# Second edge layer of a graph network: the one-hots of a chunk as eight tensor-with-number comparisons on VectorE

**Profile.** One profiled execution on the slowest core, in us unless ns is written; L12 is line 12 of the kernel. 1 busy time (PEld: TensorE's weight loads), 2 busy tenths in 40 slices (PEclk: granted clock), 3 DMA queues, 4 the chain that ended last, 5 costly groups with the idle time before them and its releaser, 6 DMA issues. The chain is left out here.

```text
span 6113.8 us, 102965 instructions
## 1 busy us (share of the span) xinstructions
PE 4642.6 (76%) x25343; PEld 3098.0 (51%) x25344; DVE 2616.5 (43%) x6122; ACT 1487.0 (24%) x2924; POOL 3171.5 (52%) x3357
## 2 busy tenths in 40 slices
PE   6555555555555558888888888888899999999998
PEld 3444444444444445555555555556544544444444
DVE  7666666666666644444444444444322310000000
ACT  5211111111111133333333333333211211111000
POOL 3677777777777757777777777776000000000000
PEclk9555555555555578888888888887799999999999
DMA  7333333323333334444444444443455456565564
GB/s 245 94 96 96 96 96 96 94 82 91 96 96 96 96 110 130 136 126 135 136 128 133 136 131 131 136 131 104 137 159 159 134 195 196 191 198 189 196 197 152
DMA packets 449084, 821.03 MB, mean 134 GB/s; under 512 B 235632, under 2 KB 259747, under 8 KB 432789
## 3 DMA queue, kind: packets, MB, share of 16 engines
q1 hardware_dynamic: 323438, 519.99, 26.1%
q0 software_dynamic: 111856, 215.78, 13.2%
q10 hardware_dynamic: 13696, 84.07, 3.7%
HBM read 702.73 MB, written 117.41 MB: 134 GB/s over the span
## 5 line engine op out<-in xcount | busy, mean ns | idle before, releaser
L1023 POOL DMA_INDIRECT parts<-scratch_table,parts x1604 | 1515.2, 945 | 550.1 <-issue 488.1
L1521 POOL DMA_INDIRECT parts<-scratch_table,parts x1604 | 1528.6, 953 | 497.4 <-issue 478.4
L190 PE MATMUL e_win<-parts 128*128 128x64 f32 x3232 | 783.4, 424 | 971.9 <-DMA parts<-scratch_table,parts 950.2
L190 PEld LDWEIGHTS e_win<-parts 128*128 128x128 f32 x3232 | 720.4, 328 | 1041.7 <-issue 969.7
L1906 PE MATMUL p3S<-ring,parts 128*128 128x512 bf16 (+1 forms) x5733 | 1179.0, 368 | 23.8 <-DMA ring<-scratch_counts 17.5
L1906 PEld LDWEIGHTS p3S<-ring,parts 128*128 128x128 bf16 x5733 | 543.9, 98 | 645.7 <-issue 32.5
L1638 DVE TENSOR_TENSOR parts<-e_p,parts 128x512 f32<-128x512 f32 x404 | 279.0, 691 | 1145.4 <-PE e_p L1574 846.0
L190 PEld LDWEIGHTS e_win<-e_onehot,e_msg 128*128 128x128 f32 x3232 | 476.2, 211 | 244.2 <-issue 216.2
L227 DVE TENSOR_SCALAR parts<-e_iota,dst_rel,weight 128x64 f32<-128x64 f32 x1616 | 443.3, 336 | 241.6 <-issue 240.9
L1554 PE MATMUL e_p<-h,we 64*128 64x512 f32 x808 | 282.8, 783 | 337.9 <-DMA h<-in_edge_T 329.5
L1561 PE MATMUL e_p<-parts,we 128*128 128x512 f32 x808 | 519.0, 730 | 1.8 <-DVE parts L1645 1.6
(11 more groups left out here) (264 smaller groups left out, 4258.6 us busy)
## 6 DMA issues: line engine op xcount, KB each, us to landing
ring<-scratch_counts SPq DMA_DIRECT2D x336, 896.0 KB, 4.6
h<-in_time_rows SPq DMA_DIRECT2D x101, 1024.0 KB
h<-in_edge_T SPq DMA_DIRECT2D x101, 512.0 KB, 4.1
parts<-scratch_table,parts POOLq DMA_INDIRECT x3208
scratch_table<-scratch_table SPq DMA_DIRECT2D x3072, 0.5 KB
scratch_counts<-h ACTq DMA_DIRECT2D x12, 3136.0 KB
scratch_counts<-type_mem ACTq DMA_DIRECT2D x12, 3136.0 KB
scratch_table<-type_mem SPq DMA_DIRECT2D x33, 512.0 KB, 2.8
```

Source lines behind the costliest of these rows:

```text
L190: last = nc.tensor.matmul(win[:, 0:W], rows[:, j, :], onehot[:, j, :], start=(j == 0), stop=(j == J - 1))
L1023: pool.indirect_dma_start(rows[:, half * NB + b, j, :], None, A["table0"], bass.IndirectOffsetOnAxis(ap=staged[:, half, b * J + j:b * J + ...
L1521: pool.indirect_dma_start(rows[:, half * NB + b, j, :], None, A["table1"], bass.IndirectOffsetOnAxis(ap=staged[:, half, b * J + j:b * J + ...
```

**Starting point.**

| what | value |
|---|---|
| median of 3 runs | 6113.23 us (6109.58 to 6116.74) |
| the profiled execution: its own time / its span | 6115.6 / 6113.8 us |
| TensorE matmul busy | 4642.6 us (76%) |
| VectorE busy | 2616.5 us (43%), 6122 instructions |
| ScalarE busy | 1487.0 us (24%) |
| GpSimd busy | 3171.5 us (52%) |
| mean granted TensorE clock | 0.774 |

**Reference program.**

```python
h = jnp.maximum(_layernorm(x, axis=-1), 0.0)
# second edge layer: x = x + _L1_gnn_ref(h, ...)
ef = jax.nn.relu(edge_attr @ We1 + be1) @ We2 + be2
tw = jax.nn.sigmoid(ts @ Wt + bt)
ef = ef * tw
row, col = (edge_index[0], edge_index[1])
combined = jnp.concatenate([x[row], ef], axis=1)
msg = jax.nn.relu(combined @ Wn1 + bn1) @ Wn2 + bn2
out = jax.ops.segment_sum(msg, col, num_segments=x.shape[0])
return out + x
```

**Modification.** Each of the two one-hots of a chunk was one operation of VectorE on 128 x (4 x width), comparing two tensors that are both read by broadcast. Now each is four operations, one a tile of 128 edges, that compare the row of column numbers with one number per partition (a column of `type_f` or `dst_rel`). The values are the same; the semaphores are incremented by the last of the four. The first edge layer (`open_weighted_window`) makes its one-hot with four such operations, which also multiply by a weight.

```diff
--- before.py
+++ after.py
@@ -1647,11 +1647,14 @@
                     if live(c - Z, edge):
 
                         k = (b - Z) % NB
-                        nc.vector.tensor_tensor(
-                            oh_type[:, k, :, :], iota_w[:, 0:TP].unsqueeze(1).to_broadcast([P, J, TP]),
-                            type_f[:, bass.ds((c - Z) * J, J)].unsqueeze(2).to_broadcast([P, J, TP]),
-                            ALU.is_equal).then_inc(s["types"], 1)
-                        open_window(s, c - Z, onehot[:, k, :, :])
+                        for j in range(J):
+                            last = nc.vector.tensor_scalar(oh_type[:, k, j, :], iota_w[:, 0:TP], type_f[:, bass.ds((c - Z) * J + j, 1)],
+                                                           None, ALU.is_equal)
+                        last.then_inc(s["types"], 1)
+                        for j in range(J):
+                            last = nc.vector.tensor_scalar(onehot[:, k, j, :], iota_w[:, :], dst_rel[:, bass.ds((c - Z) * J + j, 1)],
+                                                           None, ALU.is_equal)
+                        last.then_inc(s["onehot"], 1)
                     if live(c - ADD, edge):
                         least, span = (v[held_at(c, b, edge, ADD)] for v in m)
                         k = (b - ADD) % NB
```

**After the run.** Change in run time: -0.19%.

| | before | after |
|---|---|---|
| median, 37 runs each | 6114.34 us (6109.58 to 6121.72) | 6102.96 us (6096.69 to 6107.59) |
| ratio to before | | 0.9981, 95% interval 0.9976 to 0.9986 |
| span of the profiled execution | 6113.8 us | 6101.1 us |

The account below looks back on a forecast made before the run. The prediction took GpSimd's gathers to bound the second edge layer, with VectorE's added work hidden; 6113.2 us plus about 1 us behind the last gather gave 6114 us, 8 in 10 between 6106 and 6129.

Parts of the forecast that it names:

- GpSimd sets the pace: Second edge layer: 1,604 gathers, 1.258 us apart, were taken to set the time, four to a chunk of 5.03 us.
- VectorE's added work is hidden: Second edge layer: about 1.0 us more VectorE work a chunk was to fit in its idle time.
- 3.5 us of VectorE's work in a chunk: Second edge layer: VectorE's expected work after the change, of a chunk's 5.03 us (at the bound 4.0), so still waiting.
- the way to a slower kernel: TensorE's steps: added 1.0 us in series, 4.0 us a round against 3.3 slack, 6185 us; slower given 0.15.
- the gathers keep their pitch: GpSimd in the second edge layer: gathers stay 1.258 us apart despite VectorE's added work.
- a cost to GpSimd is not seen: GpSimd's gathers: such VectorE operations were said not to slow them, with 161 in 200 us in both layers.
- a faster kernel: Whole kernel: the outcome of a time below the expected range, given a chance of 0.04.
- the comparison with the first layer: First edge layer: VectorE at 131 us in 200 with 1,616 such operations, yet 161 gathers in 200 us, as in the second.
- the last chunks: End of the second edge layer, behind the last gather: added work shows there, about 1 us more.

**Why the forecast missed: the gathers did not keep a fixed pitch.**

The forecast was 6114 us, no change, with 6106 to 6129 as its range; the kernel took 6102.96 us, 11.4 us less.

**The main cause.** GpSimd's 1,604 gathers follow each other back to back through the second edge layer, 0.30 us apart, and set its length. Before, the 64-column one-hot (one scalar_tensor_tensor on 128x256, 477 ns, both input tensors in SBUF) held off gathers that started about 0.04 to 0.32 us into it, until some 0.35 us into it: by 0.3 us at most. 86 gathers lasted over 960 ns, and beyond the median of 945 ns they add up to 12.9 us. The change makes this one-hot in four tensor_scalar operations with one input tensor each; now 64 gathers are over 960 ns, by 3.4 us in all, and of those that started in the new operations none is longer by more than about 0.1 us. The gathers' busy time fell from 1528.6 to 1517.3 us, 11.3 us, and the last gather starts 11.3 us earlier. 9.5 of the 11.3 us are such long gathers; the rest is about 1 ns on each of the 1,604, which the first layer's gathers, untouched by the change, lost nearly as well.

Four kernels show it. With only the 64-column one-hot split, 6102.77 us: the whole gain. With only the 16-column one-hot split, 6117.15 us: none. With both one-hots as before, but the column numbers read from PSUM, 6099.77 us, and the gathers' mean is at their median of 0.944 us. With one more two-tensor operation in each chunk, 6128.90 us, 13.9 us slower. The kernel before took 6114.99 us beside these four.

The Trainium skill states this in SBUF — State Buffer, section "Who interferes with whom": a VectorE instruction with two SBUF inputs contends with a GpSimd instruction that reads SBUF, since its second input comes through the shared read interface. The traces agree: the gathers take their row numbers from SBUF, and the same one-hot lengthened them by up to 302 ns with both inputs in SBUF and by at most 3 ns with one in PSUM. In its section "SBUF: two separate sides" the Trainium skill's page also has the shared pair of ports locked for the whole instruction. Here the gathers were let go about 0.35 us into an operation of 0.477 us, and the measurement decides.

**Right: GpSimd sets the pace, and VectorE's added work is hidden.** The forecast put 1.0 us more a chunk on VectorE; it was 0.72 us (on average 1.33 from the start to the end of the eight operations, 0.61 for the two). The operations follow each other more closely than in the first layer: four of 16 columns take 0.64 us and four of 64 columns 0.73, against 1.10 there. The forecast's 3.5 us of VectorE's work in a chunk (at the bound 4.0) don't follow from its rows: 85 us in 200 are 2.1 us of a chunk's 5.03, and with 1.0 or 1.6 more 3.1 or 3.7. After the change it was 113 us in 200, 2.8 us a chunk. VectorE's idle time ahead of z fell by 0.70 us a chunk, and the idle time in front of the gathers stayed at 497 us.

**In part there, but without a cost: the way to a slower kernel.** The forecast's strongest rival had VectorE's added work in series in every step of TensorE, 4.0 us a round against 3.3 of slack. TensorE's waits for VectorE's `ef` did rise, from 1.6 to 253.7 us, 2.5 us in each of the 101 rounds. But its waits for the edge features, 3.3 us a round before, fell from 329.5 to 49.1 us: the slack took the added work in.

**Wrong: "the gathers keep their pitch" and "a cost to GpSimd is not seen".** This was the step that failed. The pitch was taken as a property of the gather. It was 1.258 us on average, but the parts could be read: median 945 ns and longest 1325 ns in the gathers' line that the forecast quoted, mean 953 ns in their group on the page. The 8 ns between mean and median, times 1,604, are 12.8 us of a wait that the view of waits doesn't list, since it lies inside the instruction. That was about what there was to gain, and the forecast put it at nothing without a reason. The change gained 11.4 us; a faster kernel had been given a chance of 0.04.

**Wrong: the comparison with the first layer.** The first edge layer has as many gathers in 200 us while VectorE is far busier (131 us in 200 against 84 to 86), so VectorE seemed harmless. But counts in 200 us (161 against 161 and 159) can't resolve half a per cent, and the first layer's one-hots read their column numbers from PSUM: its four one-hot operations have no other tensor, its two long comparisons (1213 and 962 ns) have one more, in SBUF, and of some 500 gathers that start in the long ones alone, the longest takes 962 ns. The copy to PSUM stands in the first layer's code, and its gathers' mean was at the median already. From the page of before:

```profile
L1023 POOL DMA_INDIRECT parts<-scratch_table,parts x1604 | 1515.2, 945 | 550.1 <-issue 488.1
L885 DVE TENSOR_TENSOR parts<-e_iota,key_both 128x1024 bf16<-128x1024 f32 x392 | 475.4, 1213 | 0.0
L887 DVE TENSOR_TENSOR square<-e_iota,key_both 128x784 bf16<-128x784 f32 x392 | 377.3, 962 | 0.0
```

The comparison showed that such operations don't disturb gathers; it said nothing on those of the second layer, before or after.

**Not seen: the last chunks.** About 1 us more was expected behind the last gather, and it was the only term of the sum. From the last gather's start to the layer's last addition it is 7.0 us before and 6.7 after, and to the end of the program 1854.2 and 1852.8: no increase. A difference of this size isn't resolved between single executions.

Why four small operations cost less than one large one can be worked out as an estimate. A gather starts every 1.25 us. Before, a start was held in a stretch of about 0.27 us of the one-hot, from 0.3 us at its beginning down to nothing at its end; taken as 0.135 us on average: 404 x 0.27/1.25 x 0.135 = 11.8 us. With stretches a quarter as long, four times as many, both the chance of one and its mean wait fall to a quarter: 4 x 1/16 = a quarter, 2.9 us. Measured were 12.9 us for before and 2.4 us where the wide one-hot alone was split. The formula doesn't ask which form the operations have. Whether the split alone would do, with four operations that each read two tensors, wasn't tried, so how much of this half is the shorter pieces and how much the one input tensor stays open.

**What to carry to other kernels.**

Where GpSimd's gathers set the pace, compare mean and median of their duration: the difference times the count is time lost inside the instruction, and it can lie with what VectorE runs at that moment. Operations of VectorE on two SBUF tensors are the ones to shorten, split, or give one input in PSUM, even at the price of more VectorE time, as long as VectorE waits anyway. Before another layer is taken as evidence, see that its operations read from the same memories.

**What was not expected of the hardware.**

One input tensor in SBUF is not always harmless. At the start of the layer one tensor_scalar turns the edges' types into f32 (128x1616, 1.0 us); in the kernel that reads the column numbers from PSUM, where only one other gather of 1,604 was over 960 ns, the gather that began 0.47 us into it took 1344 ns.

The interference also runs the other way, and at another moment. The new tensor_scalar operations are sometimes long (min/median/max ns):

```profile
L1655 DVE TENSOR_SCALAR e_onehot<-iota_w,dst_rel x1616: 235/247/507, 2262.0 to 4252.3; 128x64 f32<-128x64 f32 x180
```

One such case: two of these operations, one of 489 ns, and the gather that began 0.48 us before that one; then the four operations of this chunk together:

```profile
L1655 DVE TENSOR_SCALAR e_onehot<-iota_w,dst_rel x2: 249/369/489, 2358.9 to 2359.0; 128x64 f32<-128x64 f32 x2
```

```profile
2358.56 0.95 POOL L1521 DMA_INDIRECT parts<-scratch_table,parts  x1 [0.30 <-issue]
...
2358.89 0.74 DVE L1655 TENSOR_SCALAR e_onehot<-iota_w,dst_rel 128x64 f32<-128x64 f32 x4
```

Over all 1,616, those that start between 0.48 and 0.54 us behind a gather's start take 447 ns on average, between 0.60 and 0.66 us 356 ns, and between 0.78 and 1.14 us 245 ns. The two-tensor one-hot of before keeps its 477 ns there, and so does the copy of the column numbers from SBUF to PSUM, in the kernel that reads them there, keep its 217 ns. So a gather holds off a two-tensor operation hardly at all, but a tensor_scalar from SBUF to SBUF by up to 0.25 us in the middle of its 0.95 us. The Trainium skill, in SBUF — State Buffer, section "Who interferes with whom", says that tensor_scalar can, when its operands meet the conditions, enter a mode that uses two ports and contends with GpSimd, and infers that descriptor generation needs the write interface while tensor_tensor takes only the read one; these numbers fit that. Here it costs nothing, as VectorE waits later anyway. Even of VectorE's own time it takes less than the long records suggest, since the records overlap: the four operations of the case shown take 0.74 us from start to end, where four without a long one take 0.73. What it would cost a kernel that VectorE paces is not shown.
